# A gated expert stage in which the odd block's moments are taken at another place

### What is the reference?

```python
def _L1_ffn_ref(x, w_shared_in, w_shared_out, w1_shared, w2, w_gate, gate_bias):
    fx = x.reshape(S, Cx)                                   # S = 8192 tokens
    shared_out = _swiglu(fx @ w_shared_in) @ w_shared_out
    probs = softmax(fx @ w_gate + gate_bias)                # 8 experts
    top_val, top_idx = top_k(probs, 2)
    wdense = zeros((S, E)).at[arange(S)[:, None], top_idx].add(top_val)
    hid = _swiglu(fx @ w1_shared)
    routed_out = 0
    for e in range(E):
        routed_out = routed_out + wdense[:, e:e + 1] * (hid @ w2[e])
    return shared_out + routed_out
x = x + _L1_ffn_ref(_layernorm(x), ...)
```

### Which lines change?

In the stage that takes moments, the call that takes the moments of the odd block before (`n - 1`) stands behind the second piece of weighted additions of block `n`, where it stood in front of the first. The diff:

```diff
@@ -1275,14 +1275,14 @@
                 step, settle, steps = chain(dve, dve_chain, n * STEPS)
                 g_step, g_settle, g_steps = chain(dve, gate_chain, (pair + 1) * GATE)
                 add_shared(n, u)
-                if out_dram is None and u == 0 and later(n):
-                    measure(n - 1, 1)
                 add_routed(n, u, 0, step, settle)
                 add_bias(pair + 1, u)
                 if u:
                     gate_front(pair + 1, g_step, g_settle)
                 multiply(n + 1, 1 - u, 0)
                 add_routed(n, u, 1, step, settle)
+                if out_dram is None and u == 0 and later(n):
+                    measure(n - 1, 1)
                 add_routed(n, u, 2, step, settle, (lambda i: gate_back(pair + 1, i, g_step, g_settle)) if u else None)
                 multiply(n + 1, 1 - u, 1)
                 add_routed(n, u, 3, step, settle, (lambda i: gate_back(pair + 1, 8 + i, g_step, g_settle) if i < 7 else None) if u else None)
```

### What did one profiled run look like?

The page is one execution under the profiler, slowest core; times in us unless marked ns, Lnnn a source line. Parts: engine busy times, 40 slices in busy tenths (PEclk is TensorE's granted clock), DMA queues, the critical chain, the costliest instruction groups (busy, mean ns, idle before and its releaser), DMA issues. The chain is left out here.

```text
span 4111.2 us, 109089 instructions
## 1 busy us (share of the span) xinstructions
PE 3783.8 (92%) x33950; PEld 2835.7 (69%) x33950; DVE 2815.2 (68%) x10304; ACT 2378.0 (58%) x6474; POOL 1299.1 (32%) x1705
## 2 busy tenths in 40 slices
PE   4999998889989799999999997979999999999898
PEld 3666666667767588888888884436777777777644
DVE  6999998668877455555555556885666666666698
ACT  4999998322224455555555553226777676766522
POOL 2222222333332433333333332103434343433311
PEclk9999999899989899999999998989999999999999
DMA  5444444000000212222222221000000000000000
GB/s 109 40 39 39 39 40 39 5 9 0 0 3 3 27 24 23 23 23 23 23 23 23 23 23 17 0 22 1 1 1 1 1 1 1 0 1 1 12 18 20
DMA packets 137032, 74.01 MB, mean 18 GB/s; under 512 B 10897, under 2 KB 135217, under 8 KB 136369
## 3 DMA queue, kind: packets, MB, share of 16 engines
q1 hardware_dynamic: 136880, 72.44, 14.2%
HBM read 14.74 MB, written 4.19 MB: 5 GB/s over the span
## 5 line engine op out<-in xcount | busy, mean ns | idle before, releaser
L685 POOL TENSOR_SCALAR c_prob<-c_prob,c_share 128x128 f32<-128x128 f32 (+1 forms) x1032 | 427.4, 426 | 700.7 <-DVE c_share L809 699.2
L2061 ACT ACTIVATE r_prob<-banks,r_nmax 128x256 f32<-128x256 f32 x1028 | 406.7, 477 | 406.7 <-DVE r_nmax L2147 353.4
L2147 DVE TENSOR_REDUCE r_nmax<-banks 128x2 f32<-128x512 f32 x514 | 331.2, 686 | 415.1 <-PE banks L2276 415.1
L2268 PE MATMUL banks<-r_kt,r_spread 128*128 128x256 f32 x2064 | 491.8, 381 | 14.4 <-DMA r_stack<-r_parts 14.4
L379 ACT ACTIVATE a_prob<-a_sc,a_nmax 128x256 f32<-128x256 f32 x1026 | 450.7, 505 | 45.1 <-DVE a_nmax L451 41.5
L730 ACT ACTIVATE c_prob<-c_sc,c_nmax 128x128 f32<-128x128 f32 (+1 forms) x1038 | 458.6, 448 | 1.5 <-DVE c_nmax L799 1.5
L451 DVE CUSTOM_DVE_ANT_0 a_sc<-banks,a_bias 128x256 f32<-128x256 f32 x1028 | 388.0, 418 | 66.0 <-PE banks L551 54.0
L2268 PEld LDWEIGHTS banks<-r_kt,r_spread 128*128 128x128 f32 x2064 | 374.4, 191 | 56.1 <-issue 15.5
L799 DVE CUSTOM_DVE_ANT_0 c_sc<-banks,c_mask 128x128 f32<-128x128 f32 (+1 forms) x1040 | 308.7, 352 | 135.0 <-issue 50.1
L561 PE MATMUL banks<-ident,a_prob 128*128 128x128 f32 x2048 | 315.5, 277 | 27.5 <-ACT a_pt L388 17.8
L1234 DVE SCALAR_TENSOR_TENSOR g_fresh<-banks,g_weight,g_fresh 128x128 f32<-128x128 f32 x1024 | 291.8, 342 | 13.0 <-PE banks L1075 9.5
(11 more groups left out here) (287 smaller groups left out, 8027.5 us busy)
## 6 DMA issues: line engine op xcount, KB each, us to landing
a_stack<-a_parts SPq DMA_DIRECT2D x408, 64.0 KB
r_stack<-r_parts SPq DMA_DIRECT2D x408, 64.0 KB
x_stream<-in_x SPq DMA_DIRECT2D x8, 512.0 KB, 7.2
a_bias<-in_a_bias SPq DMA_DIRECT2D x4, 1024.0 KB, 8.7
out<-x_stream SPq DMA_DIRECT2D x16, 256.0 KB, 2.3
g_w<-in_g_w SPq DMA_DIRECT2D x2, 512.0 KB, 3.7
f_w<-in_f_w SPq DMA_DIRECT2D x4, 128.0 KB
g_w_in<-in_g_in SPq DMA_DIRECT2D x2, 256.0 KB, 2.5
```

Of the source, the lines that this page charges most:

```text
L685: ins = nc.gpsimd.tensor_scalar(prob[:, at, span], prob[:, at, span], 0.0, share[:, at, t:t + 1], ALU.add, ALU.mult)
L2061: ins = nc.scalar.activation(prob[:, s % 4, i, :], ps_s[:, s % 4, i * SEQ:(i + 1) * SEQ], ACT.Exp, bias=nmax[:, s % 4, i:i + 1], scale=-1.0)
L2147: nc.vector.tensor_reduce(nmax[:, s % 4, :], ps_s[:, s % 4].rearrange("p (i k) -> p i k", i=2), AX.X, ALU.min).then_inc(m_done, 1)
L2268: nc.tensor.matmul(ps_s[:, s % 4, i * SEQ:(i + 1) * SEQ], spread[:, u, q0:q0 + UQ].rearrange("p q h t -> p (q h t)"), kt[:, u, :], start=i ...
```

### How long did it take before?

| | |
|---|---|
| time, median of 3 runs | 4113.33 us (4112.68 to 4113.87) |
| profiled execution: time / span | 4112.97 us / 4111.2 us |
| PE (TensorE matmul) busy | 3783.8 us (92%) |
| DVE (VectorE) busy | 2815.2 us (68%) |
| ACT (ScalarE) busy | 2378.0 us (58%) |
| POOL (GpSimd) busy | 1299.1 us (32%) |
| the stage's 60 us from 2600 to 2660 us: PE / DVE / ACT busy | 53.73 / 52.51 / 14.73 us |

### Faster or slower?

New time over old: 0.9968, so close to no change.

The changed kernel takes 4101.68 us (median, 4099.67 to 4104.04); the kernel before, measured beside it, takes 4113.87 us (4112.68 to 4116.68). The ratio is 0.9968, 95% interval 0.9958 to 0.9978: faster by about 12 us.

The account below looks back on a forecast made before the run. VectorE was taken as the bound where the change acts: 7 pairs x 1.6 us of its waits, 11.3 us, off 4113.3 gives 4102.0, plus 0.5 us for a gate remnant gives 4102.5 us; range 4100.3 to 4106.8 us.

Parts of the forecast that it names:

- remnant: In front of the gate product in even blocks: 0.5 us of the gate wait allowed to stay, over the whole kernel.
- VectorE sets the pace and waits three times in every even block.: Seven looped pairs: VectorE is the bound, waiting 6.0 us on TensorE and 5.3 us on ScalarE's gate, 11.3 us together.
- All three waits have one origin: Even block: odd block's 1.7 us moments precede the first additions, so TensorE idles 2.83 us and hidden matmuls start late.
- The sum: Over the looped pairs: 7 x 1.6 us = 11.3 us of VectorE waits go, from 4113.3 to 4102.0 us.
- The third piece has 3.9 us to be ready in, against the 3.26 us it took.: Even block on TensorE: second piece (2.16 us) plus moments give 3.9 us; hidden matmuls end about 5.6 us after first piece.
- The strongest way to miss: Third piece stays slow, VectorE passes a 1.6 to 1.8 us wait to the odd block: 4113 to 4114.5 us; no separate chance.

### Why was the prediction right, and where a step of it failed?

**What the change was worth.** Predicted were 4102.5 us, by 11.3 us of VectorE's waits that would go, less 0.5 us for a remnant; measured were 4101.68 us, faster by about 12 us (ratio 0.9968, 0.9958 to 0.9978). The main cause of the gain is that the change shortens a stall that cost TensorE its clock. In the kernel before, TensorE stood still for 2.83 us in every looped even block, waiting for VectorE to read the first piece. Soon after it started again its clock fell to the lower level (granted 0.50, 1.2 GHz), so that the third piece took 3.26 instead of 1.98 us and the hidden matmuls 2.34 instead of 1.88 us. That 1.74 us, behind a late start, made VectorE, the bound of the stage, wait 1.6 us a pair. The change cuts the stall to 1.28 us, the clock stays at 1.00 (2.4 GHz), and the waits are gone. Two runs show it from both sides, each with TensorE's third piece starting as late as before. With the order of before and TensorE kept busy in its stall by matmuls without use, the clock stayed at 1.00 and the kernel took 4103.48 us, ratio 0.9968. With the changed order and the long stall put back, the clock fell and it took 4114.17 us, ratio 0.9997 (0.9987 to 1.0006).

The Trainium skill, "TensorE: Matmul & The Clock Gate", section "Part 1: The HAM clock gate (the "warmup" mystery)", says that TensorE's clock has two levels, that the slow one is the default, and that activity releases it. The traces agree as far as they go: behind the idle 2.83 us the clock is at 0.50 from 2648.2 to 2651.4 us, and with TensorE at work all that time it is at 1.00 again soon after (0.88 as the mean of 2651 to 2653 us, 1.00 from 2653 us).

**"VectorE sets the pace and waits three times in every even block."** Right. The waits on TensorE's pieces (6.0 us in all) and on the gate (5.3 us) are both absent after the change. The kernel without the odd blocks' moments took a further 11.8 us less in the stage, which fits those moments' own work on VectorE: about 1.7 us a block in either place. So the moments are not hidden in the changed kernel.

**"All three waits have one origin": the moments in front of the first piece make TensorE idle, and the hidden matmuls start late.** The origin is right, the path from it is where this step failed. It took the late start for the cost and passed over why four matmuls took 3.26 us. Where TensorE was kept busy in the stall, the first piece was read as late as before and the third piece started as late, yet it took 1.98 us and VectorE waited in that block neither for a piece nor for the gate. At that late start, what cost the waits was the clock after the stall. The sum didn't depend on this step: it counts the waits, whatever makes them. That the number came out without the clock in it was luck to that extent.

**"The third piece has 3.9 us to be ready in, against the 3.26 us it took."** The room was real, the size was wrong for the new order: it took 1.98 us, and the hidden matmuls 1.88 instead of 2.34 us, so that they ended about 3.75 us after VectorE's first piece where the prediction had 5.6 us. The remnant of 0.5 us at the gate didn't come. In one even block of the changed kernel the gate function ends at 2613.94 us and TensorE's fourth piece at 2615.02 us, and VectorE takes them up at 2615.95 and 2616.55 us:

```profile
2613.34 0.60 ACT L1125 ACTIVATE g_gate<-banks 128x512 f32<-128x512 f32 x1 [6.03 <-PE banks L1055]
```

```profile
2613.14 1.88 PE L1075 MATMUL banks<-g_w,g_hid 128*128 128x512 f32 x4
```

An estimate from these rows: had TensorE lost its 1.74 us here too, the gate function would have ended at 2615.68 us, still in time, and the fourth piece at 2616.76 us, about 0.2 us late. By that the earlier start alone, with slow matmuls, would have saved most of the 1.6 us a pair, as the prediction had it. No run shows this case, since in each run the shorter stall also kept the clock. What is shown is that the clock alone brings the whole gain at the late start, and that an early start adds nothing to it (217.2 us in the stage against 217.5 us).

**The sum, 7 pairs x 1.6 us.** The stage gained 12.2 us from first to last moments, 1.74 us a pair. The waits were 0.59 + 0.70 + 0.30 = 1.59 us in the pair that was read. From third piece to third piece VectorE's idle time fell by 1.51 us (30.51 - 26.77 = 3.74 us before, 28.73 - 26.50 = 2.23 us after) and its busy time by 0.27 us. The latter is overlap: in the changed kernel the third piece lasts until 2616.04 us and the gate product behind it starts at 2615.95 us, 0.09 us sooner, and such an overlap is missing at each of the three waits.

**The strongest way to miss: TensorE stays slow after a shorter stall, and a new wait gives the gain back.** It didn't happen: with a stall of 1.28 us TensorE wasn't slow. The rival named the quantity that counts, the time of the third piece. With the long stall of 2.84 us back in the changed order that piece took 3.67 us, VectorE waited 1.51 us a pair, and the time was that of before; but that is a late start as well, and not this rival's case.

**What stays open.** The medians of kernels whose stage takes about 217 us in the profile spread from 4101.68 to 4105.11 us. The kernel before differed by 2.8 us too, 4113.87 us beside the first of them and 4116.64 us beside the others, and the ratios agree (0.9967 to 0.9969); where those 3 us lie isn't shown. Nor is the time of the changed order with TensorE at its lower clock.

### What carries over to other kernels?

When an engine waits for TensorE, compare the duration of the same matmuls in other places before blaming the order: one group at 3.26 us among others at 1.88 us, with the granted clock at 0.50, is the sign here that a stall just before it cost the clock. Here it was then enough to shorten that stall, by reading first what TensorE needs back and doing other work of the reading engine behind it; the stall need not vanish. The lower clock can show only behind the stall, after the matmuls have begun again, so that stretch is the one to read. Filling the stall with matmuls of no use is a cheap test that tells a late start from a lost clock.

### What did the runs show of the hardware?

- In the changed kernel the stalls in front of the third piece, 1.07 to 1.58 us, left it at 1.98 us in all seven looped even blocks. In the kernel before, stalls of 2.61 to 3.16 us were each followed by a third piece of 2.62 to 3.68 us. With the long stall put back into the changed order, stalls of 2.62 to 3.13 us were each followed by a third piece of 2.83 to 3.67 us.
- From the second looped pair on, the third piece of the kernel before gets shorter by about 0.21 us from pair to pair (3.68, 3.48, 3.26, 3.05, 2.83, 2.62 us) behind stalls that from the third on are alike (2.83 to 2.85 us). The clock falls that much later each time: 0.1 us after the third piece starts in the second pair, 0.6 us in the fourth, 1.2 us in the last. What isn't slow in the third piece is slow in the hidden matmuls behind: 3.48 + 2.12 and 3.26 + 2.34 us are both 5.60 us.
- The loss need not be seen in the stall itself. In the kernel before, the granted clock is 1.00 all through the idle stretch of every looped even block and falls 0.1 to 1.2 us after the matmuls start again. In the changed order with the long stall put back it fell within the stall in two of the seven blocks, 0.5 and 0.3 us before the third piece, the second of which starts at 2586.78 us:

```profile
2586.50:2586.78 0.28, 0.01 (x1) 0.01 (x1) 0.28 (x2) 0.00 (x0) 0.00 (x0) 0.50 0.00 0
```

- Six extra float32 matmuls of 256 columns took 2.75 us of TensorE in each even block in the kernel before and brought the stage to 217.5 us, within 0.3 us of the changed kernel.
